# A transformer layer on one core: setup loads from two queues and by halves, queries ahead of the second half's keys, and the row minimum in two steps

## What was changed

Setup: SyncE's queue keeps x, Wkv, Wq, the mask (one partition per half of the 128, where it was 128) and the later weights; ScalarE's queue loads the gain, the null key, the first two bias tiles and the other small tensors. ScalarE makes one dummy exponential early. Statistics, inverse root, normalisation and xnT are made by halves. The queries of every pair read `wq_full` in place of a copy per pair (`wq_p`), whose loads are gone.

First attention: the pass over the sums takes its minimum from a constant (1e30) into `lowest`, and a new operation `rowmax` (128x4) takes the minimum of that and the null score, after a wait for the sums; the exponentials wait for it.

Between the attentions: output normalisation and the first half's queries, keys and values are ordered anew on all engines. Query heads 0 to 3 are computed in two groups, the first before the second half's keys; the rounding steps of the second kv head, and those that follow in the loop, come one place later.

```diff
@@ -274,26 +279,8 @@
             sp.dma_start(wq_full[:], Wq).then_inc(s_wqf, 16)
-            small = [
-                (gin_c[:], g_in.rearrange("(d o) -> d o", o=1)),
-                (gout_b[:], g_out.partition_broadcast(P)),
-                (nk_b[:], cond[0].partition_broadcast(P)),
-                (vn_b[:], cond[1].partition_broadcast(P)),
-                (vn_c[0:DH, :], cond[1].rearrange("(d o) -> d o", o=1)),
-                (vn_c[DH:P, :], cond[1].rearrange("(d o) -> d o", o=1)),
-                (nb_b[:], null_bias.partition_broadcast(P)),
-            ]
-            for dst, src in small:
-                sp.dma_start(dst, src).then_inc(s_small, 16)
-            sp.dma_start(mask_u[:], mask.partition_broadcast(P)).then_inc(s_mask, 16)
-            def load_pair(hp, s_in=None):
-                sp.dma_start(wq_p[:], Wq[:, bass.ts(hp, P)]).then_inc(s_wqp, 16)
-                sp.dma_start(bias_sb[1][:], bias[bass.ts(hp, 2), P:N, :].rearrange("h q k -> q h k")).then_inc(s_bias1, 16)
-                sp.dma_start(bias_sb[0][:], bias[bass.ts(hp, 2), 0:P, 0:P].rearrange("h q k -> q h k")).then_inc(s_bias0, 16)
-            load_pair(0)
-            sp.dma_start(wo_sb[:], Wo.rearrange("(c p) d -> p c d", p=P)).then_inc(s_wo, 16)
+            for h in range(2):
+                sp.dma_start(mask_u[DH * h:DH * h + 1], mask.partition_broadcast(1)).then_inc(s_mask, 16)
             for n, (dst, src) in enumerate([
...
@@ -305,6 +292,7 @@
                 sp.dma_start(dst, src).then_inc(ev("b_in"), 16)
+            sp.dma_start(wo_sb[:], Wo.rearrange("(c p) d -> p c d", p=P)).then_inc(s_wo, 16)
             sp.wait_ge(ev("w_chain"), W_PLACE[0, 3] + 1)
...
@@ -371,8 +359,10 @@
-            pool.wait_ge(s_dve0, 16)
-            inverse_root(rstd[:], mv[:, :, 1], T).then_inc(ev("rstd_ready"), 1)
+            for half in range(2):
+                hs = slice(half * 4, half * 4 + 4)
+                pool.wait_ge(s_dve0, 8 * half + 8)
+                inverse_root(rstd[:, hs], mv[:, hs, 1], 4).then_inc(ev("rstd_ready"), 1)
...
@@ -460,19 +456,25 @@
             root_of_squares("rms1", 1)
-            split("xn1_ready", 1, "x_split")
+            pool.wait_ge(ev("rms1_scaled"), 8)
             rope_sum(0, 0)
+            pool.wait_ge(ev("kv_ints"), 1)
             rope_sum(0, 1)
-            rope_keys(0, 0)
+            key_products(0, 0)
+            key_sum(0, 0)
             rope_sum(1, 0)
             rope_sum(1, 1)
             for n in range(UNITS_B):
                 if n:
                     normalise_b(n - 1)
+                if n in (3, 7, 11):
+                    key_sum(*{3: (1, 0), 7: (0, 1), 11: (1, 1)}[n])
                 if n // 2 + 2 < 2 * PAIRS_B:
                     rope_sum(n // 2 + 2, n % 2)
+                if n == 0:
+                    split("xn1_ready", 1, "x_split")
                 if n in (2, 6, 10):
-                    rope_keys(*{2: (1, 0), 6: (0, 1), 10: (1, 1)}[n])
+                    key_products(*{2: (1, 0), 6: (0, 1), 10: (1, 1)}[n])
                 if n == 11:
...
@@ -492,13 +494,28 @@
         def _(act):
-            act.wait_ge(s_pe0, 8)
-            act.wait_ge(s_small, 16 * 7)
-            act.activation(xnT[:], ps[:, 0:2, :].rearrange("p b c -> p (b c)"), ACT.Copy, scale=gin_c[:, 0:1]).then_inc(s_act0, 1)
+            act.dma_start(gin_c[:], g_in.rearrange("(d o) -> d o", o=1)).then_inc(ev("gain_in"), 16)
+            act.dma_start(nk_b[:], cond[0].partition_broadcast(P)).then_inc(ev("null_key_in"), 16)
+            for i in (1, 0):
+                act.dma_start(bias_sb[i][:], bias[0:2, i * P:(i + 1) * P, 0:(i + 1) * P].rearrange("h q k -> q h k")).then_inc(
+                    s_bias1 if i else s_bias0, 16)
+            for dst, src in ((nb_b[:], null_bias.partition_broadcast(P)),
+                             (vn_b[:], cond[1].partition_broadcast(P)),
+                             (vn_c[0:DH, :], cond[1].rearrange("(d o) -> d o", o=1)),
+                             (vn_c[DH:P, :], cond[1].rearrange("(d o) -> d o", o=1)),
+                             (gout_b[:], g_out.partition_broadcast(P))):
+                act.dma_start(dst, src).then_inc(s_small, 16)
+            act.wait_ge(s_ident, 1)
+            act.activation(warm[:], identf[:, 0:1], ACT.Exp)
+            act.wait_ge(ev("gain_in"), 16)
+            for half in range(2):
+                act.wait_ge(s_pe0, 4 * half + 4)
+                act.activation(xnT[:, half * HALF:(half + 1) * HALF], ps[:, half, :], ACT.Copy,
+                               scale=gin_c[:, 0:1]).then_inc(s_act0, 1)
             def exps(hp, u):
                 i, bh, W = unit(u)
-                act.wait_ge(s_added, hp * 4 + u + 1)
+                act.wait_ge(s_max, hp * 4 + u + 1)
                 for k in range(4):
...
@@ -567,8 +580,6 @@
                         continue
-                    if u == 1:
-                        load_queries(hp + 1)
                     if u == 2:
...
@@ -619,11 +630,11 @@
             act.activation(woT[:], ps[:, 0:2, :].rearrange("p b (h c) -> p (b h) c", c=D), ACT.Copy).then_inc(ev("woT_ready"), 1)
-            for half in range(2):
-                square_sums("rms1", half)
-                act.wait_ge(ev("rms1_turned"), half + 1)
-                transposed_copy(half, 6 + half, g1_c, "xn1_ready")
+            def copy_kv(kv, half):
+                act.wait_ge(ev("kv_product"), order(kv, half) + 1)
+                act.activation(kv_sb[:, halves[half], :, :].rearrange("p t (g k) c -> p t g k c", k=KVH)[:, :, :, kv, :],
+                               kv_psum(kv, half), ACT.Copy).then_inc(ev("kv_copied"), 1)
...
@@ -648,14 +659,19 @@
+            square_sums("rms1", 0)
+            act.wait_ge(ev("rms1_turned"), 1)
+            transposed_copy(0, 6, g1_c, "xn1_ready")
+            square_sums("rms1", 1)
+            copy_kv(1, 0)
+            act.wait_ge(ev("rms1_turned"), 2)
+            transposed_copy(1, 6, g1_c, "xn1_ready")
             scale_kv(0, 0)
-            for kv, half in ((1, 0), (0, 1), (1, 1)):
-                act.wait_ge(ev("kv_product"), order(kv, half) + 1)
-                act.activation(kv_sb[:, halves[half], :, :].rearrange("p t (g k) c -> p t g k c", k=KVH)[:, :, :, kv, :],
-                               kv_psum(kv, half), ACT.Copy).then_inc(ev("kv_copied"), 1)
+            copy_kv(0, 1)
             dequantise_kv(0, 0)
+            copy_kv(1, 1)
+            copy_keys(0, 0)
             scale_kv(1, 0)
-            copy_keys(0, 0)
...
@@ -791,31 +807,32 @@
-            dve.wait_ge(s_x, 16)
-            for t in range(T):
-                if t == T // 2:
+            for half in range(2):
+                if half:
                     dve.wait_ge(ev("second_half_of_x"), 16)
-                m0(dve.bn_stats(stats[:, t, :], x_sb[:, t, :]))
-            for t in range(T):
-                dve.wait_ge(s_dve0, t + 1)
-                m0(dve.bn_aggr(mv[:, t, :], stats[:, t, :]))
-            dve.wait_ge(ev("rstd_ready"), 1)
-            for t in range(T):
-                m0(dve.tensor_scalar(xh[:, t, :], x_sb[:, t, :], mv[:, t, 0:1], rstd[:, t:t + 1], ALU.subtract, ALU.mult))
-            dve.wait_ge(s_small, 16 * 7)
-            dve.wait_ge(s_wqf, 16)
+                else:
+                    dve.wait_ge(s_x, 16)
+                for t in range(half * 4, half * 4 + 4):
+                    m0(dve.bn_stats(stats[:, t, :], x_sb[:, t, :]))
+                for t in range(half * 4, half * 4 + 4):
+                    dve.wait_ge(s_dve0, half * 4 + t + 1)
+                    m0(dve.bn_aggr(mv[:, t, :], stats[:, t, :]))
             dve.wait_ge(s_wkv, 16)
             m0(dve.tensor_copy(wkk[:, 0:DH], wkv_sb[:, 0:DH]))
             m0(dve.tensor_copy(wkk[:, DH:P], wkv_sb[:, 0:DH]))
+            for half in range(2):
+                dve.wait_ge(ev("rstd_ready"), half + 1)
+                for t in range(half * 4, half * 4 + 4):
+                    m0(dve.tensor_scalar(xh[:, t, :], x_sb[:, t, :], mv[:, t, 0:1], rstd[:, t:t + 1], ALU.subtract, ALU.mult))
+            dve.wait_ge(ev("null_key_in"), 16)
+            dve.wait_ge(s_wqf, 16)
             prod = oT[:, 0, :]
             m0(dve.tensor_tensor(prod.rearrange("p (h c) -> p h c", h=HA), wq_full[:].rearrange("p (h c) -> p h c", h=HA),
                                  nk_b[:].unsqueeze(1).to_broadcast([P, HA, DH]), ALU.mult))
             dve.wait_ge(s_dve0, 27)
             m0(dve.tensor_reduce(u_sb[:], prod.rearrange("p (h c) -> p h c", h=HA), AX.X, ALU.add))
-            dve.wait_ge(s_mask, 16)
+            dve.wait_ge(s_mask, 32)
             dve.wait_ge(ev("mask_zeroed"), 2)
...
@@ -849,10 +866,16 @@
                         n = 2 * hd + b2
-                        h, t = 2 * hp + hd, 2 * (2 * bh + b2) + i
                         ins = dve.tensor_tensor_reduce(px[u][:, n, 0:W], ps[:, 2 * k + hd, b2 * W:(b2 + 1) * W], bias_sb[i][:, hd, :],
```

(129 more changed lines are left out.)

2 lines of the change are left out of this document (removed).

## The computation

```python
# x: (4, 256, 128); first attention, 16 heads of 64, one key and value head, and a null key
xn = layernorm(x, g_in)
q = (xn @ Wq) * 64 ** -0.5;  k, v = split(xn @ Wkv)
k, v = concat(null_kv[0], k), concat(null_kv[1], v)
sim = q @ k.T + concat(null_attn_bias, attn_bias)   # causal mask and padding mask -> -max
hidden = layernorm(softmax(sim) @ v @ Wo, g_out)
# second attention, 8 heads of 128, two key/value heads
xn = rms(hidden, g1)
q, k, v = xn @ qgroup(w_q).T, qgroup(xn @ qgroup(w_k).T), qgroup(xn @ qgroup(w_v).T)
q, k = rope(q), rope(k)
h = hidden + softmax(causal(q @ k.T / sqrt(128))) @ v @ qgroup(w_o).T
# 8 experts, two of them per token
out = x + h + sum(rw[:, e] * ((silu(hn @ qgroup(w1[e]).T) * (hn @ qgroup(w3[e]).T)) @ qgroup(w2[e]).T))
```

## The kernel as it stood

| what | before |
|---|---|
| median of 3 runs | 435.61 us |
| profiled execution, time / span | 434.31 us / 432.6 us |
| busy PE, DVE, ACT, POOL | 360.6, 316.1, 238.7, 164.9 us |
| chain that ended last, shares | PE 45%, DVE 20%, issue 13%, POOL 12%, ACT 6% |
| x turned (8 transpositions) | ended 10.8 us |
| first scores of the first attention | began 22.1 us |
| first scores of the second attention | began 182.3 us |

### Its profile

How to read it: one execution, slowest core, us unless ns; L and a number is a source line. 1 busy time by engine, 2 the same in 40 slices (tenths; PEclk the granted TensorE clock), 3 DMA queues, 4 the chain that set the end, 5 groups by cost and what they waited for, 6 DMA issues and landing times.

```text
span 432.6 us, 7571 instructions
## 1 busy us (share of the span) xinstructions
PE 360.6 (83%) x2626; PEld 286.5 (66%) x2626; DVE 316.1 (73%) x792; ACT 238.7 (55%) x742; POOL 164.9 (38%) x137
## 2 busy tenths in 40 slices
PE   2679798989998958566886869988988999999996
PEld 1356555566677945345765757867777778888885
DVE  4489999976663467997593964568959989986564
ACT  0449797989975436245754624465645635536431
POOL 4125364545651233746548458451350040120000
PEclk9999999999999998698898998999989999999999
DMA  4911011011100300000000001204103100000001
GB/s 118 271 31 34 25 33 42 27 34 43 31 14 2 86 0 1 2 1 0 0 2 0 2 0 42 86 2 128 44 0 86 42 2 0 2 2 2 1 12 38
DMA packets 20870, 13.93 MB, mean 32 GB/s; under 512 B 2393, under 2 KB 19937, under 8 KB 20833
## 3 DMA queue, kind: packets, MB, share of 16 engines
q1 hardware_dynamic: 16016, 10.25, 8.2%
q10 hardware_dynamic: 4816, 3.21, 2.6%
HBM read 12.92 MB, written 0.52 MB: 31 GB/s over the span
## 4 chain that ended last, share of the span: by engine, by line
PE 45%; DVE 20%; issue 13%; POOL 12%; ACT 6%; DMA 1%; SPq 1%; DVEq 0%; ACTq 0%; POOLq 0%
DVE px L853 4%; PE ps L1651 4%; PE ps L1643 4%; PE ps L1328 3%; PE ps L1346 3%; PE ps L1529 3%; POOL qrT L414 3%; PE ps L1618 3%; POOL px L419 3%; PE ps L1622 3%; PE ps L1619 2%; PE ps L1623 2%; PE ps L1310 2%; POOL px L388 2%; PE ps L1292 2%
## 5 line engine op out<-in xcount | busy, mean ns | idle before, releaser
L388 POOL TENSOR_TENSOR px<-px,rec 128x1024 f32<-128x1024 f32 (+1 forms) x32 | 46.9, 1468 | 62.2 <-DVE rec L859 62.2
L746 ACT ACTIVATE oT<-ps,weight_stat 128x512 f32<-128x512 f32 x56 | 38.3, 685 | 50.9 <-PE ps L1619 50.7
L503 ACT ACTIVATE px<-px,negm 128x129 f32<-128x129 f32 (+1 forms) x128 | 56.6, 448 | 10.4 <-DVE negm L853 10.4
L1216 DVE SCALAR_TENSOR_TENSOR oT<-ps,weight_stat,oT 128x512 f32<-128x512 f32 x56 | 41.6, 748 | 22.1 <-ACT oT L746 15.8
L853 DVE CUSTOM_DVE_ANT_0 px<-ps,bias,snull 128x128 f32<-128x128 f32 (+1 forms) x128 | 45.6, 411 | 4.3 <-PE ps L1310 3.5
L419 POOL TENSOR_TENSOR px<-px,rec 128x1024 f32<-128x1024 f32 (+1 forms) x16 | 28.6, 1790 | 40.2 <-DVE rec L1047 40.2
L1346 PE MATMUL ps<-pt,v_sb 128*64 128x128 f32 x384 | 28.0, 280 | 9.2 <-DVE pt L867 6.2
L1346 PEld LDWEIGHTS ps<-pt,v_sb 128*64 128x64 f32 x384 | 20.6, 136 | 20.9 <-DVE pt L867 11.8
L867 DVE COPY pt<-ps 128x512 f32<-128x512 f32 x32 | 21.7, 677 | 14.7 <-PE ps L1328 14.7
L1489 PE MATMUL ps<-kT,qrT 128*128 128x128 f32 (+1 forms) x128 | 32.0, 373 | 0.3 <-ACT kT L648 0.3
L1328 PE MATMUL ps<-identf,px 128*128 128x128 f32 x192 | 27.5, 279 | 5.1 <-POOL px L388 5.1
(11 more groups left out here) (236 smaller groups left out, 947.1 us busy)
## 6 DMA issues: line engine op xcount, KB each, us to landing
wraw<-in_L_ffn_w SPq DMA_DIRECT2D x12, 192.0 KB, 2.7
bias<-in_fside_16xSxS ACTq DMA_DIRECT2D x7, 256.0 KB, 2.7
bias<-in_fside_16xSxS ACTq DMA_DIRECT2D x7, 128.0 KB, 2.1
k_rot<-in_L_ffn_w SPq DMA_DIRECT2D x2, 448.0 KB, 3.3
kv_sb<-in_L_ffn_w SPq DMA_DIRECT2D x2, 448.0 KB, 3.5
kv_sb<-in_L_ffn_w SPq DMA_DIRECT2D x4, 192.0 KB, 3.1
x_sb<-in_x SPq DMA_DIRECT2D x2, 256.0 KB, 3.1
wq_full<-in_L_cond_Wq SPq DMA_DIRECT2D x1, 512.0 KB, 4.9
```

What stands on the lines that cost most here:

```text
L388: pool.tensor_tensor(px[u][:, :, 0:W], px[u][:, :, 0:W], rec[u][:].unsqueeze(2).to_broadcast([P, 4, W]), ALU.mult).then_inc(s_norm, 1)
L503: ins = act.activation(px[u][:, k, 0:W + 1], px[u][:, k, 0:W + 1], ACT.Exp, bias=negm[u][:, k:k + 1], scale=-1.0, accum_out=sums[u][:, k:k ...
L746: act.activation(gate[n % NBUF], ps[:, 2 * (n % 2), :], ACT.Silu, scale=st[n // (2 * FG) % 2][:, 2, s:s + 1]).then_inc(ev("gate_ready"), 1)
L1216: dve.scalar_tensor_tensor(out=up[n % NBUF], in0=ps[:, 2 * (n % 2) + 1, :], scalar=st[n // (2 * FG) % 2][:, 2, FG + s:FG + s + 1], in1=gat ...
```

## Timing with the edit

Change in run time: -0.8%.

The changed kernel took 432.06 us, the median of 20 runs (428.34 to 434.69); the kernel before, timed beside it, took 435.25 us, the median of 20 runs (433.56 to 436.98). The ratio is 0.992, with a 95% interval of 0.9902 to 0.9939. So the kernel is 0.8% faster, some 3.5 us, where 7.5 us were forecast.

The account below looks back on a forecast made before the run. The prediction held that nothing bounds the kernel alone and three stretches matter: setup, first attention, and between the stages. Its sum was 435.6 - 5.5 + 3 - 0.5 - 4.5 = 428.1 us, range 423.5 to 433.5 us.

Parts of the forecast that it names:

- The setup gives -5.5 us: Setup: small loads on a second queue, early table and x by halves bring xnT 5 to 6 us earlier; -5.5 us.
- -0.5 us for query loads no longer issued: First attention: ScalarE no longer issues the query loads; -0.5 us.
- The row minimum in two steps costs +3 us: Attention units: one more small waiting operation in each of 32, partly hidden, a constant may give some back; +3 us.
- The new order between the attentions gives -4.5 us: Between the attentions: first scores at about 176.5 us instead of 182.27, -5.5 us, about 1 us returned; -4.5 us.
- the give-back: Second attention's loop: two VectorE passes over the second kv head move into it, returning about 1 us.
- The strongest way to a slower kernel: Whole kernel: costly extra minimum, gain between the stages eaten in the loop, Wq delayed in setup; 442 us, slower 0.10.
- the loop eating the gain between the stages: Slower case, second attention's loop: deferred key work there eats the gain between the stages, leaving 0 of it.
- the minimum did not cost: Slower case, attention units: the extra minimum costs 0.3 us in every unit, draining VectorE and delaying exponentials; +9.6 us.
- the slower loads: Slower case, setup: weight loads issued earlier delay Wq by 3 us, leaving -2.5 us.

## Afterwards

### Why the kernel got faster, and only by half of the forecast

**The main cause.** Two parts of the change gain and the third loses. The setup alone is worth 3.3 us (ratio 0.9925) and the row minimum in two steps alone 1.3 us (0.997). The new order of the work between the attentions and in the loop, alone, costs 1.9 us (1.0043), though it brings the first scores of the second attention 7 to 8 us forward. The loss lies in the loop of the second attention: with everything that was moved in the loop put back, the kernel took 427.13 us instead of 432.06, and the intervals of the two are apart. The loop has 16 units, each told here by the start of its row maximum on VectorE; in the profile of the whole change the first scores came 10.6 us earlier than before, unit 0 9.3 us earlier, and unit 11 0.7 us later. Of the single edits one shows in the time, and it is on GpSimd: the sum of the two parts of the rotated keys was moved one unit later, behind a division of probabilities. With that sum alone put back the kernel took 428.41 us (ratio 0.9778 to 0.9909, which just reaches the changed kernel's 0.9902 to 0.9939); with the rounding steps alone put back, 432.74 us. That the loop is where the gain goes is shown. That the sum is most of it rests on four runs, and the profiles below say that it is not all.

By these ratios, and so an estimate, the new order without its moves in the loop is worth 0.9836 / (0.9925 x 0.997) = 0.994, a gain of some 2.6 us.

**How the late sum acts.** Timeline of the changed kernel at the second of the three places (units 3, 7 and 11), TensorE, GpSimd and VectorE (start us, us, engine, line, operation):

```profile
223.08 1.41 POOL L437 TENSOR_TENSOR wq_full<-kv_sb,cs_tok 128x256 f32<-128x256 f32 x2
...
226.24 0.77 PE L1497 MATMUL ps<-x_hi,wqrT 128*128 128x512 f32 x1 [4.69 <-DVE qa L1050]
...
227.24 3.12 PE L1546 MATMUL ps<-pt,kv_sb 128*128 128x256 f32 x8
228.39 2.78 POOL L409 TENSOR_TENSOR px<-px,rec 128x1024 f32<-128x1024 f32 x1 [3.90 <-DVE rec L1068]
231.14 1.26 POOL L446 TENSOR_TENSOR k_rot<-k_rot,wq_full 128x512 f32<-128x512 f32 x1
...
232.54 0.63 PE L1483 MATMUL ps<-identf,k_rot 128*128 128x128 f32 x4 [2.19 <-POOL k_rot L446]
...
237.87 1.22 DVE L1062 TENSOR_REDUCE negm<-ps 128x4 f32<-128x1024 f32 x1 [2.24 <-PE ps L1514]
```

The products of the rotation were done at 224.5 us. GpSimd then stood idle for 3.90 us, since the next thing in its order was the division (L409), which waits for the exponentials; only behind it came the sum (L446), from 231.14 us. TensorE had ended its mixing at 230.35 us and waited 2.19 us for the sum before it could turn the keys that the next scores need. The same place with the sum back behind the products:

```profile
220.60 1.28 POOL L446 TENSOR_TENSOR k_rot<-k_rot,wq_full 128x512 f32<-128x512 f32 x1
220.79 1.11 DVE L912 TENSOR_SCALAR kv_stat<-kv_stat 128x8 f32<-128x8 f32 x1
...
223.21 0.79 PE L1496 MATMUL ps<-x_hi,wqrT 128*128 128x512 f32 x1 [5.63 <-DVE qa L1049]
...
224.23 3.62 PE L1545 MATMUL ps<-pt,kv_sb 128*128 128x256 f32 x8
225.38 2.78 POOL L409 TENSOR_TENSOR px<-px,rec 128x1024 f32<-128x1024 f32 x1 [3.51 <-DVE rec L1067]
227.64 0.84 PE L1482 MATMUL ps<-identf,k_rot 128*128 128x128 f32 x4
...
231.65 1.23 DVE L1061 TENSOR_REDUCE negm<-ps 128x4 f32<-128x1024 f32 x1 [1.42 <-PE ps L1513]
```

Here the sum used the idle time ahead of the division, and TensorE went from its mixing to the keys without a wait. From the maximum of unit 7 to that of unit 8 it took 8.6 us instead of 11.8. Not all of that stays: the sum now runs beside one of VectorE's small operations, which took 1.11 us where it took 0.17 in the changed kernel, and TensorE waits 5.63 us for VectorE instead of 4.69. From unit 6 to unit 8 it took 18.0 us instead of 20.3. At the other two places the profiles show little: from unit 2 to unit 12 the kernel with the sum put back took 74.0 us and the changed one 76.7, so 2.7 us are won, and 2.2 of them here.

**Why undoing only the rounding did not help.** Waits of TensorE from unit 0 to unit 12 (us in total, times, longest): the changed kernel, then the kernel with the rounding steps alone put back, then with the sum alone put back, then with the loop's order undone:

```profile
PE ps L1497 <- DVE qa L1050: 17.0, 6, 4.7
PE ps L1483 <- POOL k_rot L446: 4.8, 3, 2.2
```

```profile
PE ps L1483 <- POOL k_rot L446: 12.6, 3, 5.0
PE ps L1497 <- DVE qa L1050: 10.3, 8, 3.1
```

```profile
PE ps L1496 <- DVE qa L1049: 19.8, 6, 5.7
PE ps L1496 <- DVE qb L1049: 2.9, 3, 1.5
```

```profile
PE ps L1498 <- DVE qa L1049: 9.5, 7, 3.1
PE ps L1484 <- POOL k_rot L446: 7.0, 3, 3.3
```

TensorE waits for two things in each round of four units: for VectorE's query rotation (`qa`), which stands behind the long chain of the levels, and then for the turned keys (`k_rot`). With the rounding steps early and the sum late, 6.7 us of the first kind vanish and 7.8 us of the second appear: the late sum ends last. With the sum early and the rounding late, the second kind is gone, but the first has grown by 2.8 us, so only 2.0 of 21.8 us are saved. With both early the sum of the two is smallest, 16.5 us (in the kernel before it was 16.7 us).

The sum alone does not recover the end of the loop, where most is lost. From the maximum of unit 10 to that of unit 12 (length, then busy us of TensorE, its weight loads, VectorE, ScalarE and GpSimd, then the granted clock), before, changed, and everything in the loop put back:

```profile
251.23:265.02 13.79, 11.51 (x59) 9.06 (x60) 4.75 (x9) 5.99 (x23) 11.67 (x9) 0.88 0.11 33
```

```profile
247.77:265.65 17.88, 11.79 (x59) 9.26 (x59) 9.79 (x16) 5.99 (x23) 11.90 (x9) 0.81 0.09 27
```

```profile
246.36:258.88 12.52, 11.54 (x59) 9.34 (x60) 4.83 (x10) 5.99 (x23) 10.14 (x9) 0.86 0.12 39
```

VectorE has seven more instructions and 5.0 us more to do there, since its minimum and levels of the experts' first weights, moved one unit later with the rounding steps, now fall into this stretch and stand ahead of the query rotation:

```profile
256.43 0.80 PE L1497 MATMUL ps<-x_hi,wqrT 128*128 128x512 f32 x1 [4.71 <-DVE qa L1050]
```

Before, TensorE's wait for `qa` in this stretch was 1.98 us. With the sum alone put back the stretch took 17.7 us, with the rounding steps and the look at the experts' weights alone put back 15.6 us, and with everything put back 12.5 us. So in the profiles the loss belongs to the moves together: neither of the two that were undone alone gives back more than 2.7 of the 7.7 us that all of them give back from unit 2 to unit 15.

The kernel with everything put back reaches unit 2 later than the one with the sum put back (190.97 us for 185.27), some 2.6 us of it at a lower clock, and the two passes over the second kv head ahead of the loop are the likely rest. In the whole time the difference between those two kernels (0.9843 and 0.9836) is inside the intervals, so their worth stays open; so does that of the two passes over the second kv head, which no run moved alone.

**The clock takes its part.** The same stretch, unit 0 to unit 12, in windows (length, then busy us of TensorE, its weight loads, VectorE, ScalarE and GpSimd, then the granted clock). Before, changed, sum back, and everything in the loop back:

```profile
185.06:265.02 79.96, 61.28 (x319) 48.84 (x320) 53.75 (x85) 42.26 (x164) 49.01 (x36) 0.91 0.02 6
```

```profile
175.76:265.65 89.89, 64.86 (x319) 50.06 (x319) 59.39 (x86) 42.60 (x165) 52.17 (x37) 0.85 0.02 6
```

```profile
174.85:259.28 84.43, 61.39 (x319) 49.13 (x319) 62.15 (x86) 42.60 (x165) 52.50 (x37) 0.88 0.02 6
```

```profile
177.95:258.88 80.93, 65.25 (x319) 50.62 (x320) 54.10 (x86) 42.11 (x164) 48.71 (x37) 0.85 0.02 6
```

TensorE does the same 319 instructions in each. The changed loop is 9.9 us longer than the one before: TensorE is idle 25.0 us (89.89 - 64.86) instead of 18.7, which is 6.3 us, and the rest, 3.6 us, is the same work at a lower granted clock, 0.85 instead of 0.91. The clock alone is not the cause: the loop with everything put back ran at 0.85 too, and took 9.0 us less, all of it idle time of TensorE (15.7 us). The loop with the sum put back is 5.5 us shorter than the changed one, but only 2.0 us of that is idle time; 2.8 us lie between unit 1 and unit 2, ahead of any part of the sum, where the changed kernel's profile had the lower clock and this one had not (windows below). Those 2.8 us are the luck of the profiled run, and are not credited to the sum. By the same token the robust part of the loop's loss is smaller than 9.9 us: with the new order alone, in a run without that low stretch, the loop took 86.73 us, 6.8 us more than before.

**The prediction, step by step.**

- *The setup gives -5.5 us, and -0.5 us for query loads no longer issued.* The direction was right and the size wrong: the setup with the query loads alone gave -3.3 us, and of its lead of 3.5 us at the first scores 1.6 us were left at the first scores of the second attention; another 1.6 us came in the experts, at a higher granted clock, and no run ties that to the setup. I had put the time at which x is there as given, at least as early as before. Loads in the pages before and after (KB each, median us from issue to landing):

```profile
x_sb<-in_x SPq DMA_DIRECT2D x2, 256.0 KB, 3.1
...
wq_full<-in_L_cond_Wq SPq DMA_DIRECT2D x1, 512.0 KB, 4.9
```

```profile
x_sb<-in_x SPq DMA_DIRECT2D x2, 256.0 KB, 4.7
wq_full<-in_L_cond_Wq SPq DMA_DIRECT2D x1, 512.0 KB, 8.0
```

  Before, statistics of all of x ran on from 3.75 us without a wait; now those of the second half wait until 7.12 us, and the eight transposes of x end at 12.3 us instead of 10.8. More loads now start beside x, from ScalarE's queue and from SyncE's own, whose weight loads moved forward. That they are what slows x is what the landing times suggest; no run took them away. The Trainium skill, "DMA: Bandwidth & Descriptors", in "Issuing engines are not separate DMA queues", says that loads of several engines run on the same 16 DMA engines and that issuing from more of them saves only the issuing; the landing times here agree (3.1 us became 4.7, 4.9 became 8.0).
- *The row minimum in two steps costs +3 us.* Wrong in sign: alone it gave -1.3 us. The small operation and its wait cost about what was taken for them, but a pass that no longer reads a scalar per row is 60 ns shorter, four times a unit. The forecast had named this and given it no number.
- *The new order between the attentions gives -4.5 us: -5.5 us at the first scores, 1 us given back in the loop.* Wrong in sign: alone it cost 1.9 us. The head start was under-rated (7 to 8 us of its own at the first scores), and the give-back was the step that failed: put at 1 us, it was 6.8 us from unit 0 to unit 12 with the order alone and 9.9 us in the profile of the whole change. With everything in the loop put back the kernel took 427.13 us instead of 432.06. The loop was taken as a body whose length does not change when steps move by one unit. It has an order on every engine, and a step put behind a wait takes on that wait.
- *The forecast time, 428.1 us.* The kernel took 432.06 us, inside the range of 423.5 to 433.5 us, but the gain was less than half of the 7.5 us that were forecast. The errors: setup and loads 6.0 - 3.3 = 2.7 us too much, row minimum 3 + 1.3 = 4.3 us too little, order 4.5 + 1.9 = 6.4 us too much; 2.7 - 4.3 + 6.4 = 4.8 us, close to the 4.0 us by which the time lies above the forecast. That the time fell inside the range is luck: large errors of opposite sign stood in a sum that looked nearly right.
- *The strongest way to a slower kernel* had three parts. Of these the loop eating the gain between the stages came true and more; the minimum did not cost, and the slower loads fit with a setup that fell 2 to 3 us short.

### What to carry to other kernels

When work is moved later in an in-order engine's program, ask what it will stand behind, not how long it takes: a sum of 1.26 us, put behind an operation that waits for another engine, cost some 3.6 us by the medians (2.7 us of it can be seen in the profiled loop), while ahead of it there was idle time. When one wait goes, look at the next: TensorE had two waits in each round, and undoing the cause of one made the other longer. Before crediting a head start, follow it to the end of the stage with the starts of each unit, before and after; here a head start of 9.3 us was gone by unit 11. A change of several parts should be split on the chip, since here two gains hid a loss, and the kernel with the lowest median of this study (427.13 us) is the change without its moves in the loop.

### What the runs showed of the hardware

One kernel's time went up and down with its granted clock: the changed kernel took 428.34 us at a mean of 0.974 and 434.69 us at 0.951. Windows over the same unit (maximum of unit 1 to that of unit 2), first in the changed kernel, then with the sum put back, before that sum has any part in it:

```profile
181.56:188.97 7.41, 6.43 (x17) 4.05 (x18) 3.38 (x7) 3.28 (x15) 3.66 (x3) 0.54 0.00 0
```

```profile
180.66:185.27 4.61, 3.63 (x17) 2.52 (x18) 3.28 (x7) 3.28 (x15) 3.33 (x3) 1.00 0.00 0
```

TensorE did the same 17 matmuls, in 6.43 us at a granted clock of 0.54, close to the lower of its two levels (1.2 GHz), and in 3.63 us at the upper one (2.4 GHz); it had been idle for 2.00 us just ahead in both. So where the clock falls is not settled by the order of the instructions alone, and a single profile can put 3 us on or off a unit.

The experts, whose instructions are the same in every kernel of this study, came in two forms too, told apart by the granted clock between 310 and 320 us. In four profiles (before, changed, row minimum alone, rounding steps put back) it was 0.83 there, and from the last unit's row maximum to the end TensorE's 993 instructions took 137.7 to 138.0 us; in the four others it was 1.00 and they took 136.3 us. The stretch was 151.2 to 151.5 us long in the first four and 149.9 to 150.1 us in the others.

A small operation of VectorE took seven times its length beside GpSimd. In the timeline after, of both engines:

```profile
192.01 1.26 POOL L404 TENSOR_TENSOR qrT<-qa,qb 128x512 f32<-128x512 f32 x1
192.07 1.22 DVE L906 TENSOR_TENSOR kv_stat<-kv_stat 128x8 f32<-128x8 f32 x1
193.23 1.26 POOL L434 TENSOR_TENSOR k_rot<-kv_sb,cs_tok 128x512 f32<-128x512 f32 x1
193.33 1.19 DVE L907 TENSOR_SCALAR kv_stat<-kv_stat 128x8 f32<-128x8 f32 x1
```

L907 is the operation that took 0.17 us where GpSimd stood still in the kernel before (there line 883, at 161.91 us), and each of the two ended when GpSimd's operation did. The Trainium skill, "SBUF — State Buffer", in "Who interferes with whom", says that a VectorE instruction with two SBUF inputs or in a 2-port mode and a GpSimd instruction that reads SBUF take turns, the later one waiting for the whole of the other. The ends of these operations agree with it. It is likely a part of why the chain of the levels holds up `qa` by several us, and it depends on what GpSimd does at that moment, so it changes when work is moved.
